# Sort loop of a graph kernel: the running counts as two 16-bit terms, the transposed one-hot matrix in 16 bits, and the look-up as two 16-bit products per tile

## The chip, the cores and the metric

The kernel runs on one core of a Trainium2 chip, as one launch. The metric is the time of one execution on the device, in microseconds (us); of several runs the median is given. The engines are named as in the profile: PE is TensorE (PEld its weight loads), DVE is VectorE, ACT is ScalarE, POOL is GpSimd, SP is SyncE, which here only issues transfers (DMA).

## The reference, cut to what matters

A graph has 3125 nodes with 256 features and 50000 edges (`src`, `dst`, a type and a vector each). Two graph layers and two feed-forward layers follow one another:

```python
edge_index = jnp.stack([src, dst])
x = x + _L0_gnn_ref(_layernorm(x), edge_index, edge_type_64, ...)   # attention over the edges of each dst
x = x + _L0_ffn_ref(_layernorm(x)[None], ...)[0]
x = x + _L1_gnn_ref(_layernorm(x), edge_attr_3, ..., edge_index)     # segment sum over dst
x = x + _L1_ffn_ref(_layernorm(x)[None], ...)[0]
```

Both graph layers sum over all edges with the same `dst`. The kernel therefore first sorts the edges by groups of destination nodes. No step of the reference is a sort; the sort is the kernel's own means.

## The kernel before, in words

`build_sort` (from line 130) is the first large stage. The 50000 edges lie in tiles of 128 (`EP`), and four tiles (`U`) make one step; there are 98 steps (`ST`). The 3125 nodes are 25 node tiles of 125 (`P`). Each edge has `hi`, the number of its node tile (26 values with one for padding, `NH`), and `lo`, the place of its node in the tile (0 to 124). A first pass on PE (line 388) counts the edges per node; from these counts DVE works out `start`, the first place of each node's edges in the sorted list, a table of 125 by 26 numbers in fp32.

Then comes the loop over the 98 steps that the change touches. Each engine has its own program, and semaphores tie them:

- SP reads, four steps ahead at most, two rows of each step's edges, spread over all partitions (lines 288 and 290, tiles `row` and `row_lo`). When a node tile's dense results are to be stored, SP first waits until DVE has written them (line 302, two transfers), and all later rows are queued behind that wait.
- DVE, `prepare(s)`: a one-hot matrix of `lo` (line 486, `lo_hot`), the transposed one-hot matrix (line 521, `lo_hot_t`, 512 columns, written in fp32 from 16-bit rows), and four operations that count, for each edge, the earlier edges of its tile with the same `dst` (line 528, `junk`, `earlier`).
- PE, `count(s)`: four 16-bit products (line 397) that add up, per node, the edges of the step's tiles. DVE, `add_counts(s)`: adds to them the counts of the step before (line 540, `run`, 125 by 4 times 26, fp32).
- PE, `look(s)`: per tile one fp32 product (line 410) of the transposed one-hot matrix with the table of the tile before, so that each edge gets the row of its node: 26 numbers into PSUM (`ps_base`). The profile shows two records, each with its own weight load, for each fp32 product.
- DVE, `settle(s)`: picks of these 26 numbers the one of the edge's node tile (lines 546 and 549), adds `earlier` and writes `place`, the edge's place in the sorted list (line 554). Before it overwrites one of the four `place` tiles it waits for the scatters of four steps ago.
- POOL: per step four scatters (line 326, indirect DMA), each of 128 edge records to their places in `rec_d`. The loop's output is this list; the next stage, `build_reload`, reads it.

The order on DVE is `prepare(s + 1)`, `add_counts(s + 1)`, `settle(s)`, `beside(s)`; on PE `count(s + 1)`, `look(s + 1)`, and then what runs beside the sort. Beside it the layer norm of the nodes is done, and from step 20 (`QKV`) on, one node tile every three steps: PE turns it (line 445), multiplies it with three weight matrices in fp32 (lines 456 and 458), and DVE takes the results (lines 619 and 622, `kv` and `qf`) and splits `qf` into three 16-bit terms (line 627). `count(s + 2)` stands behind these products in PE's queue.

The same splitting of an fp32 number into 16-bit terms by a copy and a subtraction is used for `qf`, there with the copy on ACT (line 373).

Of the kernel before, what the change touches and what calls it, by code (L numbers as in the profile page):

```python
# [12 lines left out]
ALU = mybir.AluOpType  # L13
ACT = mybir.ActivationFunctionType
F32 = mybir.dt.float32
BF16 = mybir.dt.bfloat16
# [9 lines left out]
P = 125  # L26
# [5 lines left out]
EP = 128  # L32
U = 4
# [97 lines left out]
def build_sort(nc, m, a, x_room, rows, vec, half):  # L131
# [7 lines left out]
    NH = NT + 1  # L139
    RR, RP, RK = 4, 4, 3  # L140
    STATS, NORM, QKV = 0, 14, 20
    with ExitStack() as ctx:
        sem = Sems(nc, ctx)

        def sb(name, shape, dt=F32):
            return ctx.enter_context(nc.sbuf_tensor(f"o_{name}", shape, dt))
# [22 lines left out]
        start = sb("start", [P, NH])  # L169
# [3 lines left out]
        of_tile_i = sb("of_tile_i", [STEPS, U], I32)  # L173
        row = [sb(f"row{r}", [EP, U * EP]) for r in range(RR)]
        row_lo = [sb(f"row_lo{r}", [EP, U * EP], BF16) for r in range(RR)]
        lo_hot_t = [sb(f"lo_hot_t{b}", [EP, U, EP]) for b in range(2)]
        junk = sb("junk", [EP, U, EP], BF16)
        earlier = [sb(f"earlier{b}", [EP, U]) for b in range(2)]
        run = [sb(f"run{b}", [P, U, NH]) for b in range(2)]
        picked = sb("picked", [EP, U, NH])  # L180
        base = sb("base", [EP, U])
        place = [sb(f"place{r}", [EP, U], U32) for r in range(RP)]
# [16 lines left out]
        ps_base = [ps(f"ps_base{b}") for b in range(2)]  # L199
# [19 lines left out]
        s_rank = sem("o_rank")  # L219
        s_cnt = sem("o_cnt")  # L220
        s_run = sem("o_run")
        s_look = sem("o_look")
        s_pick = sem("o_pick")
        s_place = sem("o_place")
# [151 lines left out]
        def _(pe):  # L376
# [25 lines left out]

            def look(s):
                b = s % 2
                pe.wait_ge(s_run, s + 1)
                if s >= 2:
                    pe.wait_ge(s_pick, 2 * s - 2)
                for u in range(U):
                    table = run[b][:, u - 1, :] if u else run[1 - b][:, U - 1, :] if s else start[:, :]
                    last = pe.matmul(ps_base[b][:, u * NH:(u + 1) * NH], lo_hot_t[b][0:P, u, :], table,  # L410
                                     start=True, stop=True)
                last.then_inc(s_look, 1)

            pe.wait_ge(s_key, 1)
# [12 lines left out]
            for s in range(-1, ST):  # L427
# [3 lines left out]
                if s == NORM:  # L431
# [4 lines left out]
                    for k in range(2):  # L436
                        last = pe.matmul(ps_q[0:P, 0:D], qe_all[:, k, :], w_q[:, k, :], start=k == 0, stop=k == 1)
                    last.then_inc(s_bias_mm, 1)
                j = slot(s, QKV)
                if j is not None:  # L440
# [3 lines left out]
                    for k in range(2):  # L444
                        last = pe.transpose(ps_t[:, k * 128:k * 128 + P], m.h[:, j, k * 128:(k + 1) * 128],
                                            m.ident[0:P, 0:P])
# [15 lines left out]
        def _(dve):  # L462
# [54 lines left out]
            def prepare(s):  # L517
                b, r = s % 2, s % RR
                hot(s, b)
                dve.wait_ge(s_row[r], 32 * (s // RR) + 32)  # L520
                dve.tensor_scalar(lo_hot_t[b].rearrange("p u q -> p (u q)"), row_lo[r][:, :], m.part[:, 0:1], None,
                                  ALU.is_equal)
                if s:
                    dve.wait_ge(s_rank, s)
                if s >= 2:
                    dve.wait_ge(s_place, s - 1)
                for u in range(U):
                    last = dve.scalar_tensor_tensor(junk[:, u, :], row[r][:, u * EP:(u + 1) * EP],
                                                    dst_f[:, U * s + u:U * s + u + 1], m.before[:, :],
                                                    ALU.is_equal, ALU.mult, accum_out=earlier[b][:, u:u + 1])  # L530
                last.then_inc(s_rank, 1)

            def add_counts(s):
                b = s % 2
                dve.wait_ge(s_cnt, s + 1)
                if s:
                    dve.wait_ge(s_run, s)
                    dve.wait_ge(s_look, s)
                before = run[1 - b][:, U - 1, :] if s else start[:, :]
                dve.tensor_tensor(run[b][:, :, :], ps_cnt[0:P, 0:U * NH].rearrange("p (u n) -> p u n", n=NH),  # L540
                                  before[:, None, :].to_broadcast([P, U, NH]), ALU.add).then_inc(s_run, 1)

            def settle(s):
                b = s % 2
                dve.wait_ge(s_look, s + 1)
                dve.tensor_tensor(picked[:, :, :], ps_base[b][:, 0:U * NH].rearrange("p (u n) -> p u n", u=U),
                                  hi_hot[:, U * s:U * s + U, :], ALU.mult).then_inc(s_pick, 1)
                dve.wait_ge(s_pick, 2 * s + 1)
                dve.tensor_reduce(base[:, :], picked[:, :, :], AX.X, ALU.add).then_inc(s_pick, 1)
                if s >= RP:  # L550
                    dve.wait_ge(s_sent[s % RP], 16 * U * (s // RP))
                dve.wait_ge(s_rank, s + 1)
                dve.wait_ge(s_pick, 2 * s + 2)
                dve.tensor_tensor(place[s % RP][:, :], base[:, :], earlier[b][:, :], ALU.add).then_inc(s_place, 1)  # L554
# [73 lines left out]
                                          ).then_inc(s_left, 1)  # L628

            dve.wait_ge(s_pre, START)  # L630
            prepare(0)
            add_counts(0)
            for s in range(ST):
                if s + 1 < ST:
                    prepare(s + 1)
                    add_counts(s + 1)
                settle(s)
                beside(s)

# [2253 lines left out]
```

## Time and profile before

| what | value |
|---|---|
| timed runs, median of 3 | 3130.97 us (3125.95 to 3131.48) |
| the profiled execution, span from first to last instruction | 3318.0 us, 46937 instructions |
| the profiled execution, other times | none is given; the span is its only time |
| busy share of the span: PE, PEld, DVE, ACT, POOL | 76%, 57%, 68%, 42%, 45% |
| sort loop in the span | about 96 to 694 us |

The profile is of one execution. A row of a group of instructions reads: line, engine, operation, output and inputs, shapes, count, then the busy time and the mean time of one in ns, then the idle time of the engine before them and what ended most of it. A row of a timeline reads: start, duration, engine, line, operation, shapes, count, and in brackets the idle time before it with its releaser. "issue" means that the profile shows nothing that was waited for; "remote" means that a semaphore ended the wait but no instruction of the trace accounts for it. Matmuls are pipelined, and their ends are modelled.

### The profile page before, as it was taken

How to read it: one execution, taken by the hardware profiler on the slowest of the kernel's cores; microseconds unless marked ns; L12 is line 12 of the kernel's file. 1: busy time of each engine (PE TensorE's matmuls, PEld its weight loads, DVE VectorE, ACT ScalarE, POOL GpSimd, SP SyncE). 2: the span in 40 equal slices, each digit the busy share in tenths (PEclk: the TensorE clock that was granted, in tenths of full speed). 3: DMA queues.
4: the chain of work that ended last, by engine and by line, in shares of the span. 5: the costliest groups of instructions: out<-in, count | busy, mean ns of one | idle time of the engine just before them, and what ended most of it. 6: DMA issues, size and time to landing. Idle time of an engine off the chain costs nothing. (4 is left out here: it accounts for less than half of the span.)

```text
span 3318.0 us, 46937 instructions
## 1 busy us (share of the span) xinstructions
PE 2517.3 (76%) x13339; PEld 1883.0 (57%) x13339; DVE 2245.1 (68%) x5246; ACT 1406.5 (42%) x5149; POOL 1489.7 (45%) x1404
## 2 busy tenths in 40 slices
PE   6545666534677777777369969999999879999997
PEld 3434444422444444444247746666666667799997
DVE  8655555626788888887688849999999952022221
ACT  1000000000455555557242338888888822233332
POOL 0566666625555555541000046666666304344342
PEclk9966566656788888888679979999999969999999
DMA  4222332375676767764500066666666571322223
GB/s 113 64 59 76 87 88 75 90 39 182 192 213 213 216 211 216 222 203 109 117 0 1 10 192 200 198 199 199 197 199 197 133 223 25 87 36 38 38 37 66
DMA packets 288291, 419.61 MB, mean 126 GB/s; under 512 B 118887, under 2 KB 200651, under 8 KB 287720
## 3 DMA queue, kind: packets, MB, share of 16 engines
q0 software_dynamic: 91456, 234.61, 24.9%
q1 hardware_dynamic: 167218, 180.43, 20.5%
q10 hardware_dynamic: 29366, 1.56, 0.8%
q8 instruction: 115, 1.88, 0.2%
q14 instruction: 136, 1.11, 0.1%
HBM read 358.58 MB, written 61.03 MB: 126 GB/s over the span
## 5 line engine op out<-in xcount | busy, mean ns | idle before, releaser
L1314 POOL DMA_INDIRECT g_rows<-h_d,src x416 | 455.4, 1095 | 647.9 <-POOLq L74 418.4
L966 POOL DMA_INDIRECT a_strip<-kv_d,src x416 | 403.3, 969 | 419.6 <-DVE x L1109 190.5
L326 POOL DMA_INDIRECT rec_d<-o_rec_in,o_place x392 | 399.4, 1019 | 284.4 <-DVE o_place L554 154.7
L997 ACT ACTIVATE x<-a_strip,x 128x64 f32<-128x64 f32 x1664 | 408.4, 335 | 219.7 <-PE a_psv L1042 168.0
L1042 PE MATMUL a_psv<-x 128*125 128x260 f32 x832 | 318.0, 489 | 168.2 <-issue 94.6
L410 PE MATMUL o_ps_base<-o_run,o_lo_hot_t 125*128 125x26 f32 x782 | 168.8, 369 | 208.2 <-DVE o_run L540 104.8
L1042 PEld LDWEIGHTS a_psv<-x 128*125 128x125 f32 x832 | 155.9, 224 | 258.3 <-issue 143.6
L410 PEld LDWEIGHTS o_ps_base<-o_run,o_lo_hot_t 125*128 125x128 f32 x782 | 156.9, 298 | 217.9 <-issue 109.1
L1412 PE MATMUL g_psa<-g_msg,g_hot 128*125 128x256 f32 x832 | 232.3, 403 | 58.0 <-issue 53.8
L1412 PEld LDWEIGHTS g_psa<-g_msg,g_hot 128*125 128x125 f32 x832 | 140.3, 188 | 173.9 <-issue 159.9
L1022 PE MATMUL a_psq<-q,a_ht 125*128 x1248 | 217.7, 335 | 22.1 <-DVE a_ht L1100 15.6
L1140 DVE TENSOR_TENSOR agg<-agg,a_psv 125x260 f32 x416 | 173.9, 418 | 76.9 <-DMA lo_rows_d<-o_turned_b 42.0
L2475 DVE TENSOR_TENSOR e_w1s<-e_psy,e_room 128x256 f32<-128x256 f32 x56 | 23.8, 425 | 290.4 <-PE e_psy L2678 290.4
L2569 POOL DMA_INDIRECT x_d<-e_w1s,e_listed x56 | 110.4, 1971 | 225.3 <-DVE e_w1s L2477 217.6
L2666 PE MATMUL e_psh<-e_w1s,e_h_t 128*128 128x128 f32 x1792 | 209.3, 275 | 0.0
L2678 PE MATMUL e_psy<-e_w,e_w2s 128*128 x896 | 204.3, 382 | 3.8 <-DMA e_w<-in_L_ffn_W2p 3.8
L2666 PEld LDWEIGHTS e_psh<-e_w1s,e_h_t 128*128 128x128 f32 x1792 | 204.6, 192 | 0.2
L1022 PEld LDWEIGHTS a_psq<-q,a_ht 125*128 125x128 bf16 x1248 | 144.3, 116 | 92.4 <-issue 40.9
L2678 PEld LDWEIGHTS e_psy<-e_w,e_w2s 128*128 128x128 f32 x896 | 167.2, 192 | 24.8 <-issue 4.0
L2748 ACT ACTIVATE e_w2s<-e_psh,e_b 128x128 f32<-128x128 f32 x448 | 128.5, 368 | 121.7 <-PE e_psh L2666 121.6
L1458 DVE TENSOR_TENSOR agg<-agg,g_psa 125x256 f32 x416 | 168.2, 404 | 3.3 <-PE g_psa L1412 2.1
L373 ACT ACTIVATE q<-o_qf 125x256 bf16<-125x256 f32 x75 | 31.0, 414 | 297.8 <-DVE o_qf L622 209.1
(436 smaller groups left out, 5506.2 us busy)
## 6 DMA issues: line engine op xcount, KB each, us to landing
a_row<-rows_d SPq DMA_DIRECT2D x104, 256.0 KB
hot_d<-x SPq DMA_DIRECT2D x104, 250.0 KB
g_hot<-hot_d SPq DMA_DIRECT2D x104, 250.0 KB
o_row<-dst_rows_d SPq DMA_DIRECT2D x98, 256.0 KB
o_row_lo<-lo_rows_d SPq DMA_DIRECT2D x98, 128.0 KB
e_w<-in_L_ffn_W1p SPq DMA_DIRECT2D x8, 1024.0 KB
e_w<-in_L_ffn_W2p SPq DMA_DIRECT2D x8, 1024.0 KB
a_strip<-kv_d,src POOLq DMA_INDIRECT x416
```

Source lines behind the costliest of these rows:

```text
L326: pool.indirect_dma_start(out=m.rec_d[:, :], out_offset=bass.IndirectOffsetOnAxis(ap=place[s % RP][:, u:u + 1], axis=0), in_=rec_in[:, U * ...
L410: last = pe.matmul(ps_base[b][:, u * NH:(u + 1) * NH], lo_hot_t[b][0:P, u, :], table, start=True, stop=True)
L966: pool.indirect_dma_start(out=strip[:, lane.start + u, place:place + 2, :].rearrange("p a d -> p (a d)"), out_offset=None, in_=m.kv_d[:, : ...
L997: act.activation(msg[b][:, u, h, 0:HD], strip[:, lane.start + u, place, h * HD:(h + 1) * HD], ACT.Copy, scale=w[:, k * U + u, h:h + 1])
L1022: last = pe.matmul(ps_q[b][:, u, :], ht[b][0:P, u * EP:(u + 1) * EP], m.q[:, j, k, :], start=k == 0, stop=k == 2)
L1042: pe.matmul(ps_v[u % 2][:, 0:H * HW], hot[b][:, u, :], msg[b][:, u, :, :].rearrange("p h d -> p (h d)"), start=True, stop=True).then_inc(s ...
L1140: dve.tensor_tensor(agg, agg, ps_v[u % 2][:, 0:H * HW], ALU.add).then_inc(s_add, 1)
L1314: pool.indirect_dma_start(out=rows[r][:, u, 64:576], out_offset=None, in_=m.h_d[:, :], in_offset=bass.IndirectOffsetOnAxis(ap=m.src[:, s * ...
L1412: last = pe.matmul(ps_a[k][:, u % 2, :], hot[s % RH][:, u, :], msg[s % RM][:, u, :], start=True, stop=True)
L1458: dve.tensor_tensor(m.agg[:, j, :], m.agg[:, j, :], ps_a[u // 2][:, u % 2, :], ALU.add).then_inc(s_sum, 1)
L2666: last = pe.matmul(ps_h[b][:, c * EP:(c + 1) * EP], own[b][:, k, c * 128:(c + 1) * 128], xt[b][:, k, :], start=k == 0, stop=k == 1)
L2678: last = pe.matmul(ps_y[b][:, 0:D], ht[b][:, c, :], w2[:, e, c, :], start=c == 0, stop=c == NF - 1)
```

## The change

The counts `run` (and `start`) get two 16-bit tiles beside them: a 16-bit copy, and the 16-bit copy of what the first leaves. DVE makes both after each `add_counts`, two operations with two waits on new semaphores. The transposed one-hot matrix is written in 16 bits. In `look` each tile's fp32 product becomes two 16-bit products that add up in PSUM, one with each term; `look` waits for the second term in place of `run`. `start` is split once before the loop.

```diff
--- before.py
+++ after.py
@@ -173,10 +173,12 @@
         of_tile_i = sb("of_tile_i", [STEPS, U], I32)
         row = [sb(f"row{r}", [EP, U * EP]) for r in range(RR)]
         row_lo = [sb(f"row_lo{r}", [EP, U * EP], BF16) for r in range(RR)]
-        lo_hot_t = [sb(f"lo_hot_t{b}", [EP, U, EP]) for b in range(2)]
+        lo_hot_t = [sb(f"lo_hot_t{b}", [EP, U, EP], BF16) for b in range(2)]
         junk = sb("junk", [EP, U, EP], BF16)
         earlier = [sb(f"earlier{b}", [EP, U]) for b in range(2)]
         run = [sb(f"run{b}", [P, U, NH]) for b in range(2)]
+        terms = [sb(f"terms{b}", [P, 2, U, NH], BF16) for b in range(2)]
+        start_terms = sb("start_terms", [P, 2, NH], BF16)
         picked = sb("picked", [EP, U, NH])
         base = sb("base", [EP, U])
         place = [sb(f"place{r}", [EP, U], U32) for r in range(RP)]
@@ -219,6 +221,8 @@
         s_rank = sem("o_rank")
         s_cnt = sem("o_cnt")
         s_run = sem("o_run")
+        s_half = sem("o_half")
+        s_part = sem("o_part")
         s_look = sem("o_look")
         s_pick = sem("o_pick")
         s_place = sem("o_place")
@@ -402,13 +406,15 @@
 
             def look(s):
                 b = s % 2
-                pe.wait_ge(s_run, s + 1)
+                pe.wait_ge(s_part, s + 2)
                 if s >= 2:
                     pe.wait_ge(s_pick, 2 * s - 2)
                 for u in range(U):
-                    table = run[b][:, u - 1, :] if u else run[1 - b][:, U - 1, :] if s else start[:, :]
-                    last = pe.matmul(ps_base[b][:, u * NH:(u + 1) * NH], lo_hot_t[b][0:P, u, :], table,
-                                     start=True, stop=True)
+                    for k in range(2):
+                        table = (terms[b][:, k, u - 1, :] if u else terms[1 - b][:, k, U - 1, :] if s
+                                 else start_terms[:, k, :])
+                        last = pe.matmul(ps_base[b][:, u * NH:(u + 1) * NH], lo_hot_t[b][0:P, u, :], table,
+                                         start=k == 0, stop=k == 1)
                 last.then_inc(s_look, 1)
 
             pe.wait_ge(s_key, 1)
@@ -540,6 +546,20 @@
                 dve.tensor_tensor(run[b][:, :, :], ps_cnt[0:P, 0:U * NH].rearrange("p (u n) -> p u n", n=NH),
                                   before[:, None, :].to_broadcast([P, U, NH]), ALU.add).then_inc(s_run, 1)
 
+            def split_counts(s):
+                b = s % 2
+                dve.wait_ge(s_run, s + 1)
+                dve.tensor_copy(terms[b][:, 0, :, :], run[b][:, :, :]).then_inc(s_half, 1)
+                dve.wait_ge(s_half, s + 2)
+                dve.tensor_tensor(terms[b][:, 1, :, :], run[b][:, :, :], terms[b][:, 0, :, :], ALU.subtract
+                                  ).then_inc(s_part, 1)
+
+            def split_start():
+                dve.tensor_copy(start_terms[:, 0, :], start[:, :]).then_inc(s_half, 1)
+                dve.wait_ge(s_half, 1)
+                dve.tensor_tensor(start_terms[:, 1, :], start[:, :], start_terms[:, 0, :], ALU.subtract
+                                  ).then_inc(s_part, 1)
+
             def settle(s):
                 b = s % 2
                 dve.wait_ge(s_look, s + 1)
@@ -628,12 +648,15 @@
                                           ).then_inc(s_left, 1)
 
             dve.wait_ge(s_pre, START)
+            split_start()
             prepare(0)
             add_counts(0)
+            split_counts(0)
             for s in range(ST):
                 if s + 1 < ST:
                     prepare(s + 1)
                     add_counts(s + 1)
+                    split_counts(s + 1)
                 settle(s)
                 beside(s)
```

## Rows read from the trace of the kernel before

**Rows 1.** Page, costliest groups: POOL's scatters.
```profile
L326 POOL DMA_INDIRECT rec_d<-o_rec_in,o_place x392 | 399.4, 1019 | 284.4 <-DVE o_place L554 154.7
```

**Rows 2.** Timeline of POOL, one period: three of its 12 scatters.
```profile
546.57 0.97 POOL L326 DMA_INDIRECT rec_d<-o_rec_in,o_place  x1 [2.57 <-DVE o_place L554]
...
550.44 1.11 POOL L326 DMA_INDIRECT rec_d<-o_rec_in,o_place  x1 [0.30 <-issue]
...
560.84 0.97 POOL L326 DMA_INDIRECT rec_d<-o_rec_in,o_place  x1 [0.30 <-issue]
```

**Rows 3.** Waits of 96 to 690 us: total us, times, longest us.
```profile
POOL rec_d L326 <- DVE o_place L554: 154.7, 23, 92.5
...
DVE o_run L540 <- remote: 114.0, 22, 12.4
```

**Rows 4.** Timeline of DVE, the same period of three steps.
```profile
544.75 0.27 DVE L540 TENSOR_TENSOR o_run<-o_ps_cnt,o_run 125x104 f32<-125x104 f32 x1 [5.21 <-remote]
544.93 0.26 DVE L546 TENSOR_TENSOR o_picked<-o_ps_base,o_hi_hot 128x104 f32<-128x104 f32 x1
545.23 0.26 DVE L549 TENSOR_REDUCE o_base<-o_picked 128x4 f32<-128x104 f32 x1
545.62 0.16 DVE L554 TENSOR_TENSOR o_place<-o_base,o_earlier 128x4 uint32<-128x4 f32 x1
...
548.77 0.26 DVE L540 TENSOR_TENSOR o_run<-o_ps_cnt,o_run 125x104 f32<-125x104 f32 x1
...
551.99 0.49 DVE L521 TENSOR_SCALAR o_lo_hot_t<-o_row_lo,part 128x512 f32<-128x512 bf16 x1 [1.27 <-DMA o_row_lo<-lo_rows_d]
...
553.48 0.26 DVE L540 TENSOR_TENSOR o_run<-o_ps_cnt,o_run 125x104 f32<-125x104 f32 x1
...
563.65 0.27 DVE L540 TENSOR_TENSOR o_run<-o_ps_cnt,o_run 125x104 f32<-125x104 f32 x1 [6.69 <-remote]
```

**Rows 5.** Timeline of PE, the third step of that period.
```profile
553.79 1.91 PE L410 MATMUL o_ps_base<-o_run,o_lo_hot_t 125*128 125x26 f32 x8 [1.98 <-issue]
555.52 3.26 PE L456 MATMUL o_ps_vk<-o_w_vk,o_h_t 128*125 128x512 f32 x4
...
559.48 0.35 PE L397 MATMUL o_ps_cnt<-o_hi_hot,o_lo_hot 128*125 128x104 bf16 x4
```

**Rows 6.** Timeline of DVE at the kernel's start: a cast within SBUF.
```profile
3.01 0.23 DVE L126 CAST iota<-iota_i 128x128 f32<-128x128 int32 x1 [3.01 <-POOL after L119]
```

**Rows 7.** Timeline of all engines, 537 to 538.6 us: a scatter beside DVE's work.
```profile
537.39 0.67 DVE L486 TENSOR_TENSOR o_lo_hot<-iota,o_lo 128x500 bf16<-128x500 f32 x1
...
537.52 1.38 POOL L326 DMA_INDIRECT rec_d<-o_rec_in,o_place  x1 [0.30 <-issue]
537.98 0.48 DVE L521 TENSOR_SCALAR o_lo_hot_t<-o_row_lo,part 128x512 f32<-128x512 bf16 x1
...
538.37 0.34 DVE L528 SCALAR_TENSOR_TENSOR o_junk<-o_row,o_dst_f,before 128x128 bf16<-128x128 f32 x1
```

**Rows 8.** Timeline of PE in the attention stage: 12 small 16-bit products.
```profile
1004.98 0.64 PE L1031 MATMUL a_psr<-rel_b,a_ht 64*128 64x64 bf16 x12
```

**Rows 9.** Timeline of PE, the third step of another period.
```profile
302.98 3.75 PE L456 MATMUL o_ps_vk<-o_w_vk,o_h_t 128*125 128x512 f32 x4
306.53 1.91 PE L458 MATMUL o_ps_q<-o_w_q,o_h_t 128*125 128x256 f32 x4
308.23 0.54 PE L397 MATMUL o_ps_cnt<-o_hi_hot,o_lo_hot 128*125 128x104 bf16 x4
```

**Rows 10.** Windows: us, busy PE, PEld, DVE, ACT, POOL; granted clock, DMA, GB/s.
```profile
553.80:558.10 4.30, 4.30 (x11) 2.85 (x12) 2.99 (x14) 0.42 (x1) 3.28 (x4) 0.50 0.03 5
558.10:564.90 6.80, 2.66 (x18) 2.07 (x16) 1.08 (x5) 0.00 (x0) 2.90 (x3) 1.00 0.02 2
```

**Rows 11.** Groups of PE in 96 to 690 us: the dense products.
```profile
L456 PE MATMUL o_ps_vk<-o_w_vk,o_h_t 128*125 128x512 f32 x100 | 89.8, 1050 | 0.0
...
L458 PE MATMUL o_ps_q<-o_w_q,o_h_t 128*125 128x256 f32 x100 | 33.6, 470 | 0.0
```

## The prediction

> **What bounds the kernel now.** The change lies in the sort loop, so that loop is read first, then the loop's slowest queue, then one period of it. The page's costliest groups name the POOL queue: the loop ends in 392 scatters, four in each of its 98 steps, 1.019 us each on average [rows 1], with 0.30 us from one to the next [rows 2]. The next stage reads what they wrote, so the loop ends when the last one has landed. The waits of the loop [rows 3] say how far POOL is held up: 154.7 us on `o_place`, 92.5 us of it the wait before the first step, so 62.2 us inside the loop. More than that no speed of VectorE (DVE) or TensorE (PE) can give back.
>
> Where are the 62.2 us? From step 20 to step 95 the loop has a period of three steps, 25 times, because every third step puts the dense products of one node tile (L456, L458) on PE. One period on DVE goes from the `o_run` after the long gap to the next of its kind [rows 4]: 544.75 to 548.77, 4.02 us with no idle time on DVE (step A); 548.77 to 553.48, 4.71 us with 1.27 us of waiting for a row transfer (step B); 553.48 to 563.65, 10.17 us, of which DVE idles 6.69 us before its next `o_run` (step C). In C, PE does look (1.73 us to the next start), the dense products (3.96 us) and then count, whose records end at 559.83 [rows 5]; DVE needs that count. Together 18.90 us, while POOL's 12 scatters take 15.24 us, 546.57 to 561.81 [rows 2]. So POOL is idle about 3 us per period, and the chain DVE to look to dense products to count to DVE sets the end, as the trace stands.
>
> One thing the trace doesn't explain: count's records end at 559.83, DVE starts at 563.65. Such gaps are labelled "remote" and come to 114.0 us in 22 waits [rows 3]. This execution's span is 3318.0 us; the page has no other time of it, and the median of the timed runs, 3130.97 us, is 187.0 us shorter. If timed runs lack these gaps, a period there is 18.90 less some 3.7, or 15.2 us, against 12 x 1.32 = 15.8 us on POOL: then POOL is the bound and the chain has 0.6 us to spare. I carry both readings.
>
> **The change, term by term.** All in us per step.
>
> *Split (added).* A copy and a subtraction on DVE, each behind a semaphore wait. A waited-for operation of 0.26 us lets the next start 0.30 us after its own start (L546 to L549 [rows 4]), so a wait costs 0.04. Copy: the nearest row is a cast of 128 columns, 0.23 [rows 6]. Subtraction of 104 columns: as L546, 0.26. Sum 0.23 + 0.04 + 0.26 + 0.04 = 0.57. Bounds: two operations of almost no width (L554, 0.16 [rows 4]) give 0.40; two of L528's kind, 128 columns and two tensors (0.34 [rows 7]), give 0.76. Nothing excludes either; an in-order engine can't take less than nothing for them. Behind the two waits stand `o_picked` of the step before, `o_place`, and with it POOL's four scatters; behind the subtraction waits look. Look, which began 0.31 after `o_run` began, begins 0.57 later.
>
> *Transposed one-hot in 16 bits (L521).* Now 0.49 [rows 4]. Half the bytes are written; the trace has no operation of this kind with 16 bits on both sides. Bounds: nothing saved, or down to 0.23 as the cast, 0.26 saved. Taken: the middle, 0.13.
>
> *Look (PE).* Each fp32 product now is two records, each with its weight load; two 16-bit products per tile are again eight pairs. Their start-to-start cost falls: 12 pairs with 128 weight columns and 64 streamed take 0.64 us [rows 8], so eight take 0.43 instead of 1.73: 1.30 saved. Upper bound: two counts of 0.54 at the half clock [rows 9], 1.08, and 0.65 saved. I take the former, since its weights have look's 128 columns.
>
> *Clock.* In this period the granted clock is 0.50 until 558.1 and 1.00 after [rows 10], that is 4.3 after look began and 2.58 into the dense products. If the rise keeps this distance from PE's first work, it comes 0.57 later, while the dense products begin 0.73 earlier (0.57 - 1.30): 1.30 us more of them run at 1.2 GHz instead of 0.65 us at 2.4, a loss of 0.65. A period that is cold anyway loses nothing: there the products take 5.25 to count's start [rows 9]. Bounds: 0; or all periods cold, 3.75 + 1.91 = 5.66 [rows 9] against the mean of (89.8 + 33.6)/25 = 4.94 [rows 11], 0.72 lost. Taken: 0.33.
>
> *What lies on the path.* Step A is DVE-bound and gets the split; in B the row transfers are the bound. SP sends them only after the tile's `o_kv` of A (L619) is taken, so they land 0.57 later, and B's 1.27 us of idle time covers its own split (beyond that, DVE itself would be the bound). After the landing only L521 counts: A and B together +0.57 - 0.13 = +0.44. C: +0.57 - 1.30 + 0.33 = -0.40. One period: +0.04, and 25 of them: +1.0 us. The other steps have no dense products: like A (4.02 [rows 4]) they take DVE less than POOL's 4 x 1.32 = 5.28, POOL falls behind, and that covers the 0.44. Only the last long wait for `o_place` grows, once, by 0.57. Sum: about +1.6 us on the 3318.0 us of this execution. In the other reading, with POOL the bound, the chain's +0.04 is hidden in 0.6, and only POOL's own speed counts.
>
> *POOL's speed.* A scatter with DVE idle takes 0.97 (the one at 560.84 [rows 2, 4]); the one at 537.52 took 1.38 beside L486 and L521 [rows 7]. On average 1.019 [rows 1]: 0.049 x 392 = 19 us in all, caused by some 2.5 us per step of DVE work with two SBUF inputs or at double rate (0.67 + 0.49 + four of 0.34). The split adds 0.23 + 0.26 = 0.49 of that kind and L521 gives 0.13 back: 19 x 0.36/2.5 = +2.7 us if it scales. Bounds: 0, if they never meet; and the third rival's price below. So +1.6 in the one reading and +2.7 in the other; with 2 us on the median the forecast is **3133 us**, no change that can be told.
>
> The Trainium skill, "SBUF — State Buffer", section "Who interferes with whom", speaks against the change here: a VectorE copy in a two-port mode holds the port pair it shares with GpSimd for the whole instruction, and the other fully blocks. The slow scatter beside L486 and L521 agrees with it. By that rule the price is not the scaled 2.7 us but that of the third rival below.
>
> **Rivals.**
> *The look saving wins (faster).* The split costs its lower bound 0.40, L521 saves 0.26, the clock doesn't move: A and B +0.14, C 0.40 - 1.30 = -0.90, a period -0.76, 25 of them -19 us: 3112. For it: C is the longest step and PE is what it waits for. Against: if POOL is the bound in timed runs, there is nothing to gain, and both bounds have to fall together. Half of it, 3122, is as likely within this case.
> *The clock takes it back (slower).* All periods cold: C 0.57 - 1.30 + 0.72 = -0.01, a period +0.43, +11 us: 3142. It decides as soon as the loss passes about 0.5 per period. For it: in this period the full clock comes only 2.58 into the dense products [rows 10]. Against: the products alone are long.
> *The split blocks POOL (slower).* If in every step one scatter stands still for the whole copy, 98 x 0.23 = 23 us: 3154. It needs DVE and POOL to keep step so that they meet each time, and POOL to be the bound. For it: the 1.38. Against: of the period's 12 scatters only the one at 550.44 took over 1.02 [rows 2].
> *It doesn't do what it says.* If 16-bit pairs cost as counts do (1.08), and the clock costs half of what was taken, C is 0.57 - 0.65 + 0.17 = +0.09 and a period +0.53: +13 us, 3144.
>
> **How the numbers follow.** A measurement of this kernel can tell about 0.2%, 6.3 us, from no change. Forecast, no change: 0.51. Look wins: 0.24. Clock: 0.15; POOL blocked: 0.06; weights no cheaper: 0.04. So faster 0.24, same 0.51, slower 0.25. The range takes most of the first rival and of the clock's, 3114 to 3148; the widest split (0.76) and the POOL case lie outside.
>
> **What would show it.** Right: in the profile after, eight look records in under 0.7 us at half clock; copy and subtraction at 0.2 to 0.27 each; step A longer by 0.4, C shorter by 0.3 to 0.7; POOL's waits inside the loop near 62 us. Wrong: POOL's mean scatter above 1.06 (blocked), clock 1.00 gone from the windows after the dense products (clock), or the "remote" gaps changing by more than 20 us, for which I have no account.

## The result, and the profile after

The kernel after took 3116.36 us (median of 5 runs, 3112.8 to 3120.28) against 3130.97 us before (median of 5 runs, 3125.95 to 3134.27): a ratio of 0.9956, 95% interval 0.9946 to 0.9967, some 14 us or 0.44% faster. The second time it was run, at the end, it took 3118.3 us, ratio 0.9965 (0.9951 to 0.9978). The profiled execution after has a span of 3111.0 us and a time of 3112.8 us.

The profiled execution of before that the prediction read (3318.0 us, mean granted clock 0.854) was 187 us longer than the timed runs, for a reason that stays open; a second profile of the unchanged kernel has a span of 3121.0 us, a time of 3122.92 us, a mean granted clock of 0.879 and no "remote" gap. All comparisons below go by that second one, called "before".

The groups of the sort loop, 90 to 640 us of the span, before (count, busy us and mean ns of one, then the engine's idle time ahead of them; the first row answers to [rows 1, 3], the products to [rows 11]):

```profile
L326 POOL DMA_INDIRECT rec_d<-o_rec_in,o_place x392 | 400.1, 1021 | 212.6 <-issue 114.1 <-DVE o_place L554 98.4
L410 PE MATMUL o_ps_base<-o_run,o_lo_hot_t 125*128 125x26 f32 x782 | 160.3, 356 | 118.6 <-DVE o_run L540 118.6
...
L456 PE MATMUL o_ps_vk<-o_w_vk,o_h_t 128*125 128x512 f32 x100 | 91.5, 1067 | 0.0
L486 DVE TENSOR_TENSOR o_lo_hot<-iota,o_lo 128x500 bf16<-128x500 f32 x100 | 66.9, 670 | 0.2
...
L521 DVE TENSOR_SCALAR o_lo_hot_t<-o_row_lo,part 128x512 f32<-128x512 bf16 x98 | 48.7, 497 | 34.7 <-DMA o_row_lo<-lo_rows_d 34.7
...
L458 PE MATMUL o_ps_q<-o_w_q,o_h_t 128*125 128x256 f32 x100 | 37.9, 519 | 0.0
```

The same groups after:

```profile
L330 POOL DMA_INDIRECT rec_d<-o_rec_in,o_place x392 | 391.9, 1000 | 212.5 <-issue 110.1 <-DVE o_place L574 102.4
...
L462 PE MATMUL o_ps_vk<-o_w_vk,o_h_t 128*125 128x512 f32 x100 | 91.0, 1062 | 0.0
L492 DVE TENSOR_TENSOR o_lo_hot<-iota,o_lo 128x500 bf16<-128x500 f32 x100 | 67.0, 671 | 0.1
...
L527 DVE TENSOR_SCALAR o_lo_hot_t<-o_row_lo,part 128x512 bf16<-128x512 bf16 x98 | 37.5, 383 | 21.7 <-DMA o_row_lo<-lo_rows_d 21.7
L416 PE MATMUL o_ps_base<-o_terms,o_lo_hot_t 125*128 125x26 bf16 x782 | 37.4, 182 | 157.5 <-DVE o_terms L554 157.5
L464 PE MATMUL o_ps_q<-o_w_q,o_h_t 128*125 128x256 f32 x100 | 36.3, 501 | 0.0
...
L554 DVE TENSOR_TENSOR o_terms<-o_run,o_terms 125x104 bf16<-125x104 f32 x98 | 26.2, 267 | 3.3
...
L552 DVE CAST o_terms<-o_run 125x104 bf16<-125x104 f32 x98 | 22.0, 224 | 3.4
```

**The POOL rows are the key.** The last scatter ends 9.6 us plus busy plus idle time after the span's start: before 9.6 + 400.1 + 212.6 = 622.3 us, after 614.1. The idle time is the same in both, and is what must be: 92.5 to 93.3 us before the first scatter, and 391 times 0.30 us between two. Inside the loop POOL waits only once before (0.7 us, at 602.0 us) and never after, where the first profile showed 62.2 us [rows 3]. The loop ends 8.2 us earlier because the same 392 scatters last 1.000 us on average instead of 1.021. The stages behind the loop take 2498.7 us before and 2496.9 after.

**The chain of the periods got shorter too**, and that is needed for the 8.2 us (below). The means over the 25 periods, from the start of one `o_run` to the next (step A, B and C as in the prediction):

| | A | B | C | period |
|---|---|---|---|---|
| before | 4.07 | 5.10 | 7.27 | 16.44 |
| after | 4.62 | 4.99 | 6.26 | 15.87 |
| after, second profile | 4.64 | 4.98 | 6.47 | 16.09 |

Step C of one period, the rows of the timeline that bound it; before (answers to [rows 4, 5]):

```profile
350.24 0.26 DVE L540 TENSOR_TENSOR o_run<-o_ps_cnt,o_run 125x104 f32<-125x104 f32 x1
...
350.55 1.91 PE L410 MATMUL o_ps_base<-o_run,o_lo_hot_t 125*128 125x26 f32 x8 [2.64 <-DVE o_run L540]
...
352.28 3.75 PE L456 MATMUL o_ps_vk<-o_w_vk,o_h_t 128*125 128x512 f32 x4
...
357.42 0.35 PE L397 MATMUL o_ps_cnt<-o_hi_hot,o_lo_hot 128*125 128x104 bf16 x4
...
357.81 0.27 DVE L540 TENSOR_TENSOR o_run<-o_ps_cnt,o_run 125x104 f32<-125x104 f32 x1 [4.09 <-PE o_ps_cnt L397]
```

And after:

```profile
344.72 0.26 DVE L546 TENSOR_TENSOR o_run<-o_ps_cnt,o_run 125x104 f32<-125x104 f32 x1
345.01 0.21 DVE L552 CAST o_terms<-o_run 125x104 bf16<-125x104 f32 x1
345.26 0.27 DVE L554 TENSOR_TENSOR o_terms<-o_run,o_terms 125x104 bf16<-125x104 f32 x1
...
345.59 0.39 PE L416 MATMUL o_ps_base<-o_terms,o_lo_hot_t 125*128 125x26 bf16 x8 [3.05 <-DVE o_terms L554]
...
345.82 3.75 PE L462 MATMUL o_ps_vk<-o_w_vk,o_h_t 128*125 128x512 f32 x4
...
351.00 0.35 PE L401 MATMUL o_ps_cnt<-o_hi_hot,o_lo_hot 128*125 128x104 bf16 x4
...
351.38 0.27 DVE L546 TENSOR_TENSOR o_run<-o_ps_cnt,o_run 125x104 f32<-125x104 f32 x1 [2.77 <-PE o_ps_cnt L401]
```

Read the starts. Look begins 0.31 us after `o_run` before and 0.87 after (the split); from look to the dense products it is 1.73 and 0.23 us; the dense products take 5.14 and 5.18 us to count's start.

**Why a scatter is short or long.** One scatter of before that met the 0.67 us one-hot on DVE (timeline, answers to [rows 7]):

```profile
427.53 0.67 DVE L486 TENSOR_TENSOR o_lo_hot<-iota,o_lo 128x500 bf16<-128x500 f32 x1
427.67 1.37 POOL L326 DMA_INDIRECT rec_d<-o_rec_in,o_place  x1 [0.30 <-issue]
```

And two of after:

```profile
430.01 0.67 DVE L492 TENSOR_TENSOR o_lo_hot<-iota,o_lo 128x500 bf16<-128x500 f32 x1
430.07 1.45 POOL L330 DMA_INDIRECT rec_d<-o_rec_in,o_place  x1 [0.30 <-issue]
...
556.25 0.71 DVE L492 TENSOR_TENSOR o_lo_hot<-iota,o_lo 128x500 bf16<-128x500 f32 x1
556.25 0.97 POOL L330 DMA_INDIRECT rec_d<-o_rec_in,o_place  x1 [0.30 <-issue]
```

The first two scatters end 0.84 us after the one-hot ends (428.20 to 429.04, 430.68 to 431.52). The third started with the one-hot, lost nothing, and the one-hot took 0.04 us longer instead. So a scatter is held from about 0.13 us (0.97 - 0.84) after its start until the DVE operation then running ends, if that operation came first. Not every operation does this: six scatters of before met `kv` (L619, one input in PSUM) with up to 0.6 us of it left, and took 0.96 to 0.97. The Trainium skill, "SBUF — State Buffer", section "Who interferes with whom", has such a rule: a VectorE instruction with two SBUF inputs contends with a GpSimd one that reads SBUF, and the first to issue keeps the other out. These rows agree with it, with one difference: the scatter that came first kept the one-hot waiting for 0.04 us, not for its own 0.97.

If each scatter's time over 0.97 us is put down to the operation that DVE runs 0.13 us after its start (the later one where two overlap), the one-hot has 14.5 of the 19.8 us before (52 scatters) and 7.5 of 11.6 after (54). Counted by the starts, the one-hot came first by 0.04 us or more, ran on into the scatter, and so held it, 46 times before and 27 times after (30 in the second profile of after). L521's share fell from 1.9 to 0.5, that of the subtraction for `qf` from 2.6 to 0.5. (One scatter of 2.93 us before, at the one-hot, and one of 1.88 after, elsewhere, are in these sums.) Beside the new copy (7 scatters) and the new subtraction (22) none took over 0.98: none of these operations had started more than 0.04 us ahead of the scatter and still ran 0.14 us after its start. Where one does, it holds a scatter like the others, only not for long: up to 1.08 us in all beside the subtraction (e8; 1.01 in the second profile of after), 0.99 beside the copy (e10).

### The profile page after: what moved, and what is told of

Same layout as the page of the kernel before. It is cut to its first block and busy times, and to the rows that moved or that the text cites. A ratio compares the mean times of both kernels' runs of the same rounds, so it can differ in the third digit from the quotient of the medians.

```text
span 3111.0 us, 47135 instructions
## 1 busy us (share of the span) xinstructions
PE 2348.1 (75%) x13339; PEld 1725.7 (55%) x13339; DVE 2276.0 (73%) x5444; ACT 1405.5 (45%) x5149; POOL 1481.3 (48%) x1404
## 3 DMA queue, kind: packets, MB, share of 16 engines
q8 instruction: 115, 1.88, 0.3%
## 5 line engine op out<-in xcount | busy, mean ns | idle before, releaser
L330 POOL DMA_INDIRECT rec_d<-o_rec_in,o_place x392 | 391.9, 1000 | 212.5 <-issue 110.1
L1065 PE MATMUL a_psv<-x 128*125 128x260 f32 x832 | 284.9, 447 | 128.9 <-DVE agg L1163 118.5
L1065 PEld LDWEIGHTS a_psv<-x 128*125 128x125 f32 x832 | 139.9, 200 | 208.3 <-DVE agg L1163 181.2
L1045 PE MATMUL a_psq<-q,a_ht 125*128 x1248 | 199.4, 312 | 21.6 <-DVE a_ht L1123 15.6
L1163 DVE TENSOR_TENSOR agg<-agg,a_psv 125x260 f32 x416 | 172.7, 415 | 19.9 <-PE a_psv L1065 16.5
L1045 PEld LDWEIGHTS a_psq<-q,a_ht 125*128 125x128 bf16 x1248 | 132.9, 107 | 83.6 <-issue 39.2
L416 PE MATMUL o_ps_base<-o_terms,o_lo_hot_t 125*128 125x26 bf16 x782 | 37.4, 182 | 157.5 <-DVE o_terms L554 157.5
L1381 ACT ACTIVATE g_msg<-g_vec,g_en 128x192 f32<-128x192 f32 x416 | 155.3, 456 | 0.0
```

Source lines behind the costliest of these rows:

```text
L330: pool.indirect_dma_start(out=m.rec_d[:, :], out_offset=bass.IndirectOffsetOnAxis(ap=place[s % RP][:, u:u + 1], axis=0), in_=rec_in[:, U * ...
L1045: last = pe.matmul(ps_q[b][:, u, :], ht[b][0:P, u * EP:(u + 1) * EP], m.q[:, j, k, :], start=k == 0, stop=k == 2)
L1065: pe.matmul(ps_v[u % 2][:, 0:H * HW], hot[b][:, u, :], msg[b][:, u, :, :].rearrange("p h d -> p (h d)"), start=True, stop=True).then_inc(s ...
L1163: dve.tensor_tensor(agg, agg, ps_v[u % 2][:, 0:H * HW], ALU.add).then_inc(s_add, 1)
L1381: act.activation(msg[s % RM][:, u, 64:256], vec[b][:, u, :], ACT.Copy, scale=en[s % 3][:, u:u + 1])
```

## The experiments

The columns: the ratio to the kernel before, run beside it, with its interval; from one profile each, the mean period, POOL's busy and idle time in the loop (an idle time above some 212 us is waiting inside the loop), and the end of the last scatter, in us.

| run | ratio (95%) | period | busy | idle | last scatter |
|---|---|---|---|---|---|
| before again | one run | 16.44 | 400.1 | 212.6 | 622.3 |
| after | 0.9956 (0.9946 to 0.9967) | 15.87 | 391.9 | 212.5 | 614.1 |
| e2 only short L521 | 0.9984 (0.9975 to 0.9994) | 16.15 | 394.2 | 211.6 | 615.5 |
| e3 all but short L521 | 0.9999 (0.9990 to 1.0008) | 16.38 | 395.8 | 216.9 | 622.4 |
| e4 split twice | 1.0074 (1.0060 to 1.0088) | 17.13 | 398.1 | 238.9 | 646.7 |
| e5 after, hot in four | 0.9952 (0.9936 to 0.9967) | 15.94 | 387.3 | 214.9 | 611.8 |
| e6 before, hot in four | 0.9995 (0.9985 to 1.0006) | 16.51 | 390.7 | 222.1 | 622.4 |
| e7 copy on ACT | 0.9975 (0.9966 to 0.9985) | 16.15 | 395.3 | 212.6 | 617.6 |
| e8 hot on ACT | 1.0039 (1.0024 to 1.0054) | 17.14 | 384.4 | 240.6 | 634.7 |
| e9 look seven times | 1.0012 (1.0003 to 1.0022) | 16.85 | 391.6 | 231.4 | 632.7 |
| e10 look behind dense | 0.9977 (0.9967 to 0.9986) | 15.72 | 393.4 | 212.4 | 615.5 |
| e11 both eased | 0.9947 (0.9933 to 0.9961) | 15.38 | 386.8 | 212.8 | 609.3 |
| e12 after again | 0.9965 (0.9951 to 0.9978) | 16.09 | 392.8 | 212.5 | 615.0 |

**The kernel before, unchanged.**

> The kernel before, unchanged, profiled once more, because its first profiled execution was 187 us longer than its timed runs while that of the changed kernel is not. Theory 1 (chain): without the change POOL waits for o_place inside the loop, 8 to 14 us in all, in the steps with dense products, since the fp32 look is on their path; mean scatter 1.00 to 1.02 us. Theory 2 (port): POOL never waits inside the loop, as in the changed kernel, but its scatters are slower, a mean of 1.03 us or more against 1.000, which over 392 of them is 12 us or more. Both expect a time of 3126 to 3135 us and the loop's last scatter 10 to 16 us later than the 614.1 us of the changed kernel.

One run, 3122.92 us. Neither theory was met as written: POOL hardly waits, the mean scatter is 1.021, not 1.03 or more, and the last scatter comes 8.2 us later than in the changed kernel, not 10 to 16; the time is under the 3126 to 3135 us of both. The "remote" gaps are gone, and with them POOL's waits inside the loop. The period is 16.44 us, and POOL's 12 scatters with their 0.30 us gaps take 12 x 1.32 = 15.85: the chain is the slower of the two. POOL still waits only that once, because DVE runs ahead in the first 20 steps, which have no dense products, by 11 scatters (those of earlier steps still to start when a step's `place` is written). The periods use this lead up: in steps 90 to 95 one scatter or none is left of it, and the one wait falls there. In the kernel after, 4 to 6 are left in these steps.

**The two halves of the change.** e2 is the kernel before with L521 writing 16 bits; ACT, idle there, widens the result for the fp32 look. (Here and below the new waits are left out. In e2, e3, e7 and e8 ACT's other work beside the sort moves into its loop over the steps, which these excerpts don't show.) The edit:

```diff
-dve.tensor_scalar(lo_hot_t[b]..., row_lo[r][:, :], m.part[:, 0:1], None, ALU.is_equal)
+dve.tensor_scalar(hot_b..., row_lo[r][:, :], m.part[:, 0:1], None, ALU.is_equal).then_inc(s_flip, 1)
...
+act.activation(lo_hot_t[s % 2]..., hot_b..., ACT.Copy).then_inc(s_wide, 1)
```

> The kernel before with one part of the change alone: L521 writes 16 bits, ACT (idle in the loop) widens the tile to fp32, and look stays fp32 and reads the fp32 counts; no split. Theory 1 (chain): the time stays with the kernel before, 3127 to 3135 us, ratio 0.998 to 1.002, POOL still waits inside the loop. Theory 2 (port): most of the gain is there, 3115 to 3121 us, ratio 0.995 to 0.998, mean scatter down to about 1.00 us.

e3 is the kernel after with L521 still writing fp32, which ACT narrows:

```diff
-dve.tensor_scalar(lo_hot_t[b]..., row_lo[r][:, :], m.part[:, 0:1], None, ALU.is_equal)
+dve.tensor_scalar(hot_f..., row_lo[r][:, :], m.part[:, 0:1], None, ALU.is_equal).then_inc(s_flip, 1)
...
+act.activation(lo_hot_t[s % 2]..., hot_f..., ACT.Copy).then_inc(s_thin, 1)
```

> The changed kernel with L521 back at fp32 and ACT narrowing its tile to 16 bits: split and 16-bit look are in, the shorter L521 is not. Theory 1 (chain): the gain stays, 3113 to 3120 us, POOL waits near 0 inside the loop. Theory 2 (port): the gain is gone or turns to a loss, because the split adds to what holds the port: 3128 to 3140 us, mean scatter 1.03 us or more.

The short L521 alone is worth 0.16%; the split with the cheap look alone is worth nothing. Both runs fall between the theories: in e2 the mean scatter is 1.006, but most of the gain is missing; in e3 the gain is gone, but the mean scatter is 1.010, not 1.03 or more. In e3 the scatters are 4.3 us shorter than before, but POOL waits 4 us: the period is only 0.06 shorter. Both halves together give more than their sum. The pass on ACT lies between DVE and look in both, so neither is a pure half.

**The split done twice.** e4 is the kernel after, with a copy and a subtraction into spare tiles ahead of the real ones:

```diff
+dve.tensor_copy(spare[b][:, 0, :, :], run[b][:, :, :]).then_inc(s_more, 1)
+dve.wait_ge(s_more, 2 * s + 1)
+dve.tensor_tensor(spare[b][:, 1, :, :], run[b][:, :, :], spare[b][:, 0, :, :], ALU.subtract).then_inc(s_more, 1)
+dve.wait_ge(s_more, 2 * s + 2)
```

> The changed kernel with the copy and the subtraction done twice in each step, the first time into spare tiles: DVE gets 0.57 us more per step, and look and o_place come later by that. If POOL is the bound with its queue never empty, as the profile of the changed kernel shows, only the port counts: theory 1 expects 0 to 4 us more, 3114 to 3121 us; theory 2 expects what the port costs, 4 to 10 us more. If the chain were the bound in the changed kernel, it would be 25 periods times 0.5 us or more, 12 to 30 us more.

3151.57 us, 35 us over the kernel after, and above all three ranges. A period is 1.26 us longer, and POOL's idle time has risen by 26.4 us, its busy time by 6.2. So the split is far from free: once the chain is clearly the slower one, its length shows.

**The one-hot in four short operations.** From here on the two theories that the expectations weigh are POOL's own speed (theory 1) and the chain (theory 2). e5 (on the kernel after) and e6 (on the kernel before):

```diff
-hot(s, b)
+for u in range(U):
+    last = dve.tensor_scalar(lo_hot[b][:, u, :], m.iota[:, 0:P], lo[:, U * s + u:U * s + u + 1], None, ALU.is_equal)
+last.then_inc(s_hot, 1)
```

> The kernel after, with the step's one-hot in prepare (one operation of 512 columns, 0.67 us) written by four operations of 128 columns, one per tile. Theory 1 (POOL never waits in the loop, and its time is set by how long its scatters are stretched, above all by those that meet the 0.67 us one-hot: 54 scatters of the kernel after with 7.5 of its 11.6 us over 0.97): a scatter waits at most for what is left of one short operation, so these 7.5 us fall to 2 or less, the mean scatter from 1.000 to about 0.985, POOL keeps having no waits, and the kernel is 5 to 6 us faster than the kernel after. Theory 2 (the chain DVE to look to products to count to DVE sets the end): the scatters' length is worth nothing; four operations of 0.2 us are 0.1 to 0.2 us longer per step than one of 0.67, a period of three steps gets 0 to 0.5 us longer, and the kernel is 0 to 13 us slower than the kernel after.

> The kernel before with the same edit. There the one-hot takes 52 scatters with 14.5 of the 20.0 us over 0.97. Theory 1 alone: these fall to some 4 us, the mean scatter from 1.021 to about 0.99, the kernel is 10 us faster and so nearly as fast as the kernel after. Both limits together (POOL works off a lead of DVE of 11 scatters at step 20, and the chain of before, 16.44 us per period, has used it up to 2 or 3 scatters at the end): a faster POOL runs into the chain, waits appear in the loop, and the gain stops at 3 to 5 us. Theory 2 alone: no gain, up to 13 us slower.

POOL's group in e5, then in e6:

```profile
L330 POOL DMA_INDIRECT rec_d<-o_rec_in,o_place x392 | 387.3, 988 | 214.9 <-issue 112.7 <-DVE o_place L577 102.2
```

```profile
L326 POOL DMA_INDIRECT rec_d<-o_rec_in,o_place x392 | 390.7, 997 | 222.1 <-issue 113.1 <-DVE o_place L557 109.0
```

The edit changes not only the length: the four operations are of another kind, with one tensor and one number per partition as inputs. In e5's rows of DVE:

```profile
L526 DVE TENSOR_SCALAR o_lo_hot<-iota,o_lo 128x125 bf16<-128x125 f32 x392 | 87.2, 294 | 0.0
```

They hold scatters by the same rule: 23 scatters of e5 met one that had come first, 22 of them end 0.84 us after it, and the longest takes 1.06 us. So it is the length that makes the difference, not the kind.

The scatters did about what was expected: the one-hot's share of their excess fell from 7.5 to 1.6 us (e5) and from 14.5 to 2.6 (e6), though in all the excess fell by 4.6 and 9.4 us, since other operations took some of it over. The time did not. In e6 POOL's busy time is 9.4 us shorter and its idle time 9.5 longer, of which the longer period (0.07 us, 25 times) explains 1.8 at most; the last scatter ends at 622.4 as before. **This is the run that settles the kernel before: with the chain at 16.4 to 16.5 us a period, a faster POOL is worth nothing.** "Both limits" had said 3 to 5 us; the lead was even shorter than that. In e5 half of POOL's gain is kept (611.8), and the time is that of the kernel after within the intervals.

**The copy on ACT.** e7 is the kernel after:

```diff
-dve.tensor_copy(terms[b][:, 0, :, :], run[b][:, :, :]).then_inc(s_half, 1)
...
+act.activation(terms[s % 2][:, 0, :, :], run[s % 2][:, :, :], ACT.Copy).then_inc(s_half, 1)
```

> The kernel after with the copy of the split on ScalarE (ACT), which idles there; the subtraction stays on VectorE. Theory 1: in the kernel after not one of the 7 scatters beside the copy took over 0.97 us, so the copy costs POOL nothing; the chain may grow by two hand-overs between engines, some 0.1 us per step, while POOL keeps a lead of 4 to 7 scatters: the same time within 3 us. If the copy did hold POOL (the rule for copies in a two-port mode), up to 98 x 0.22 = 21 us are given back and the kernel is faster by up to that. Theory 2: every change of the chain shows in the time, +0.1 x 3 x 25 = 7 us slower.

The ratio is 0.9975, about 6 us slower than the kernel after by its first measurement and 3 by its second (0.9965), where 3 were allowed; POOL does not wait. Its scatters are 3.4 us longer, 8.8 us of the excess at the one-hot again. Taking an operation away from DVE changed where the others stand against POOL, for the worse. No 21 us came back, so the copy had not held POOL by any such amount.

**The one-hot on ACT.** e8 is the kernel after:

```diff
-hot(s, b)
...
+last = act.activation(far[:, u, :], m.iota[:, 0:P], ACT.Abs, scale=-1.0, bias=lo[:, U * s + u:U * s + u + 1])
...
+act.activation(lo_hot[s % 2][:, :, :], far[:, :, :], ACT.Relu, scale=-1.0, bias=m.ones[:, 0:1]).then_inc(s_hot, 1)
```

> The kernel after with the step's one-hot off VectorE: ScalarE makes it two steps ahead, |column - key| in four operations and 1 - that, cut at zero, in a fifth. Theory 1: no scatter meets a one-hot on VectorE, the 7.5 us go except for what other operations take over, the mean scatter falls to about 0.98, POOL has no waits, and the kernel is 6 to 8 us faster than the kernel after, not more, however much the chain shrinks. Theory 2: VectorE loses 0.67 us per step on the chain's steps, 0.67 to 2 us per period, and the kernel is 17 to 50 us faster, unless ScalarE becomes late (its operations, some 2.5 us per step beside 0.8 of its own, would then show as waits for it).

The scatters are the shortest of all (0.981), as theory 1 said, but 3141 us: ACT is late, and PE waits for it, as its waits from 188 to 600 us show (total us, times, longest):

```profile
PE o_ps_cnt L423 <- ACT o_lo_hot L369: 157.8, 48, 5.2
```

**PE's share given back.** e9 is the kernel after, with `for u in [u for _ in range(7) for u in range(U)]` as look's loop: the eight products are issued seven times.

> The kernel after with the eight products of look issued seven times over into the same place: VectorE and the split stay as they are, and PE gets back what the change took from it (0.23 x 7 = 1.6 us from look's first product to the dense products, against 1.73 in the kernel before). Theory (two nearly equal limits, the chain of the periods and POOL's own time; the later one ends the loop): step C goes from 6.26 to about 7.7 us, a period from 15.87 to 17.3, VectorE falls behind POOL, POOL waits some 25 to 30 us in the loop, and the kernel is 20 to 30 us slower than the kernel after. Rival (POOL alone is the limit, and PE's share of the change is worth nothing): no waits of POOL, the same time within 4 us.

POOL's group:

```profile
L330 POOL DMA_INDIRECT rec_d<-o_rec_in,o_place x392 | 391.6, 999 | 231.4 <-DVE o_place L574 120.9 <-issue 110.5
```

Step C is 7.27 us, POOL waits 19 us more than in the kernel after, and the last scatter ends 18.6 us later; DVE's work, and POOL's busy time, are unchanged. The numbers are smaller than expected: the six passes more take 1.28 us (1.52 from look to the dense products, against 0.23), but the dense products behind them are 0.26 us shorter, 4.47 on average against 4.73, at a mean granted clock of 0.60 against 0.56 (its two levels are 0.50 and 1.00). The rival, that PE's share is worth nothing, is out: without the cheap look the split would have cost the kernel its gain and more (1.0012).

**Look behind the dense products.** e10 is the kernel after:

```diff
 count(s + 1)
-look(s + 1)
+if slot(s, QKV + 1) is None:
+    look(s + 1)
...
 last.then_inc(s_mm, 1)
+if s + 1 < ST:
+    look(s + 1)
```

> The kernel after with look put behind the dense products in the steps that have them, so that these start right behind count instead of waiting for the split. The chain: step C loses the 0.88 us from o_run to look and some of count's hand-over, so about 6.26 - 0.9 = 5.4 us, a period about 15.0, 25 periods 22 us less. Two limits: the kernel after is at POOL's limit (no waits, last scatter at 614), so the time stays within 4 us of the kernel after, by what the scatters' stretch does. Rival (the chain alone is the limit): 15 to 22 us faster than the kernel after.

The period fell by only 0.15 us. DVE's waits from 188 to 590 us say why:

```profile
DVE o_place L577 <- DMA rec_d<-o_rec_in,o_place: 74.2, 35, 4.1
```

In the kernel after:

```profile
DVE o_place L574 <- DMA rec_d<-o_rec_in,o_place: 7.6, 3, 4.0
```

DVE's wait for the landing of older scatters, ahead of `place`, is 74.2 us; in the kernel after it is 7.6. Step C fell from 6.26 to 4.48, and B grew from 4.99 to 6.39: the chain is shorter, and DVE stands waiting for POOL. So POOL is the limit of the kernel after. The time is 6 us above that of the kernel after by its first measurement and 4 by its second, where 4 were allowed. Between the profiled executions the difference is 6.3 us: 1.4 in the loop, with 1.5 more of busy POOL, and the rest behind it, where these kernels, alike there, differ by up to 10 us (2494.6 to 2504.3).

**Both eased.** e11 has the edits of e5 and e10.

> The kernel after with both edits, the one-hot in four operations (alone it took POOL's busy time from 391.9 to 387.3 us but let 2 us of waits appear) and look behind the dense products. Two limits: both fall, POOL has no waits, its busy time is about 386 to 388, the last scatter ends at 608 to 610 instead of 614.1, and the kernel is 4 to 6 us faster than the kernel after. Rival (POOL's time is no limit): as the run with look behind the dense products alone. Rival (the chain is none): as the run with four operations alone.

```profile
L330 POOL DMA_INDIRECT rec_d<-o_rec_in,o_place x392 | 386.8, 987 | 212.8 <-issue 108.2 <-DVE o_place L580 104.6
```

POOL's group has 386.8 us busy, no wait, and the last scatter ends at 609.3, all inside what was written. 3110.07 us is the lowest median of all, but its interval overlaps that of the kernel after.

**The kernel after, again.**

> The kernel after, unchanged, a second profile. If the shorter scatters belong to the kernel (where its operations stand against POOL's scatters), this execution shows the mean scatter at 1.000 within 0.004 again, POOL's busy time at 392 within 2 us and the last scatter at 614 within 2. If they were luck of the one execution, the mean lies anywhere between the 0.998 and 1.021 that the other kernels with a one-operation one-hot on VectorE show, and the last scatter up to 8 us later, with step times that stay (4.6, 5.0, 6.3 us) since the chain does not hang on luck.

The mean scatter is 1.002 us, POOL's busy time 392.8, the last scatter at 615.0: the shorter scatters belong to the kernel. Its step C is 0.2 us longer than in the first profile, as the dense products are (4.90 on average, against 4.73). That is some 5 us over 25 periods, and DVE's lead falls to 1 to 3 scatters in steps 90 to 95; the loop's end moved by 0.9, as POOL's busy time did. This is further evidence that the chain no longer sets the end, if by little.

## Why the prediction was wrong

The forecast, no change, failed. That the time lies in the range is in part luck: the shorter scatters, 8.2 us of the gain, stand in none of its cases.

**DVE's terms were right.** Copy 0.23 and subtraction 0.26 were 0.224 and 0.267; L521 was to save 0.13 and saved 0.114. Look begins 0.57 us later, as said. A and B together were to grow by 0.44 and grew by 0.44 (9.17 to 9.61).

**The step "What lies on the path" failed in C**: -0.40 was said, -1.01 measured. Two terms of it were mis-sized. Look was put at 0.43 from its start to the dense products, by products whose pairs took 0.053 us [rows 8]; it takes 0.23, so 1.49 was saved, not 1.30. And the clock was to take 0.33 back; the dense products take 4.81 us on average before, 4.73 after and 4.90 in the second profile of after, so it took 0.09 at most (C is 0.80 shorter there). In the direction the term named, only e9 shows something, in one profile: 1.28 us more of PE's work ahead of the dense products went with 0.26 less of them. The term assumed that the rise of the clock keeps its distance from PE's first work. The windows of two periods after (us, busy PE, PEld, DVE, ACT, POOL, granted clock, DMA, GB/s; answer to [rows 10]) show that it doesn't:

```profile
361.67:361.90 0.23, 0.23 (x9) 0.23 (x9) 0.20 (x2) 0.00 (x0) 0.23 (x1) 0.50 0.16 36
361.90:363.50 1.60, 1.60 (x8) 0.80 (x5) 1.47 (x5) 0.42 (x1) 1.29 (x2) 0.50 0.02 3
363.50:364.40 0.90, 0.90 (x2) 0.33 (x1) 0.90 (x8) 0.00 (x0) 0.60 (x2) 0.50 0.04 5
364.40:365.90 1.50, 1.50 (x7) 0.91 (x6) 0.33 (x4) 0.00 (x0) 1.20 (x2) 0.95 0.03 3
...
376.34:378.00 1.66, 1.66 (x8) 0.80 (x5) 1.53 (x5) 0.42 (x1) 1.34 (x2) 0.50 0.06 12
378.00:380.00 2.00, 2.00 (x4) 0.77 (x3) 1.17 (x9) 0.00 (x0) 1.40 (x2) 0.50 0.04 4
380.00:381.60 1.60, 1.60 (x6) 1.11 (x5) 0.00 (x0) 0.00 (x0) 1.29 (x2) 0.50 0.02 3
```

The first window is look, and the dense products start at 361.90 and at 376.34. In the first period the clock is up 2.5 us later; in the second it is still 0.50 (1.2 GHz) when they have run for 5 us. In both kernels they take anything from 3.98 to 5.26 us. With all of this a period was to cost 0.04 more and cost 0.57 less (0.35 in the second profile): -14 us (-9) over 25, where +1.0 stood.

**The step that chose between the two readings failed.** For runs without the "remote" gaps I had a period of 15.2 us from one period, and so 0.6 of slack against POOL's 15.8. That period's dense products took 3.96 [rows 5], and its step B 4.71; in the second profile the means are 4.81 and 5.10. The period was 16.44, the chain was 0.6 slower than POOL, and only DVE's early lead hid it. I had called the chain's term hidden; it was the one that had to fall first (e6).

**The step "POOL's speed" had the wrong sign**: +2.7 us was said, -8.2 measured (-7.3 in the second profile). It scaled the excess with the amount of DVE work. The excess goes by where a scatter stands against a long operation: an operation of 0.27 us that started first has at most 0.14 left after the 0.13 us, the one-hot of 0.67 us has 0.54. The new copy and subtraction hold little, a scatter here and there for 0.1 us or less; with them and the shorter L521, DVE's long one-hot stands elsewhere against POOL's scatters. The slow scatter of [rows 7] was held by L486, which is no copy: L486 ends at 538.06 and the scatter 0.84 us later, at 538.90. By the rule on copies of the Trainium skill, "SBUF — State Buffer", section "Who interferes with whom", the price was to be the third rival's 23 us; the longest scatter beside the copy takes 0.99 us (e10), so no run here shows that price.

**The rivals.** "The look saving wins" was right in its sign and named C, but expected it from a split at its lower bound and a clock that stands still; the clock part held. "The clock takes it back" and "The split blocks POOL" did not happen; "weights no cheaper" neither (1.73 to 0.23). Of the signs of being wrong one appeared: the 114.0 us of "remote" gaps [rows 3] are gone, but in both kernels, so the change is not what removed them.

**What it comes to.** The loop ends with the later of two nearly equal limits. The change lowered both: the chain by 9 to 14 us (shown to matter by e9, and by e6 from the other side) and POOL's time by 7 to 8 (shown as the one that binds after by e10 and e12). Of the measured 7 to 17 us these profiles show 7 to 8 in the loop and 2 or less behind it; the rest is not accounted for, and single executions of the kernel before differ by up to 12 us (3122.3 to 3134.1). Open: why in the changed order fewer scatters start behind the one-hot (46, then 27 and 30). Each half of the change alone does part of it (e2: 7.5 us of excess there, e3: 10.7), and moving the copy away undoes some; nothing here foretells it.

## What to carry to other kernels

Where one queue never waits, look at its lead before calling it the bound: two limits within a few per cent of each other have to be eased together, and a run that eases one alone (POOL's busy time down 9.4 us, idle time up 9.5) shows it at once. Take the length of a periodic step from the mean over all periods, not from the one period read closely. What holds a scatter of GpSimd's is what is left of the single VectorE operation that started before it, so look at the longest one rather than at the total; cutting it into short ones made the scatters shorter in both kernels, but the time shorter in neither. With the other limit eased as well (e11) the last scatter ends at 609.3 us instead of 614.1.

## What was not expected of the hardware

- A scatter of 0.97 us that meets the one-hot ends 0.84 us after the one-hot does (44 of 46 before), as a rule up to 1.45 us in all; when it starts first it loses nothing and the one-hot takes up to 0.73 instead of 0.67 us.
- Eight 16-bit products of 26 columns with 128 weight columns each take 0.23 us from the first one's start to the next work's, at a granted clock of 0.50 (361.67 to 361.90).
- The dense products of identical periods took 3.98 to 5.26 us; in the two periods shown, the granted clock rose 2.5 us after their start in one and not within 5 us in the other.
